# Two layers of attention and feed-forward: a new order of the work, unread products on TensorE, expert choice in PSUM, two more table switches, and 2 KB pieces for x and the result

## The chip, the cores and the metric

One core of one Trainium2 chip. The metric is the device time of one execution in microseconds (us), the median of three runs. PE is TensorE, DVE VectorE, ACT ScalarE, POOL GpSimd, SP the engine that issues most DMAs.

## What is computed

x has 2 batches of 1024 tokens of 128 elements, float32. Cut to what matters:

```
xn = layernorm(x)
# layer 0
s  = softmax((xn Wq^T)(xn Wk^T)^T) * NORM_FACT @ (xn Wv^T)      # per batch, 1024 keys
h  = layernorm(xn) * gamma + beta
g  = silu(xn + 0.5 * (silu(h @ dequant(fc1) + fc1_bias) @ dequant(fc2) + fc2_bias))
x  = x + s * g
xn = layernorm(x)
# layer 1
s  = out_proj(softmax over the 2 batches of q.k per head, 16 heads of 8, on v)
logits = xn @ router ; w = softmax of the top 2 of 8 experts
gate, up = xn @ gate_up[e] + bias ; act = (clip(up) + 1) * min(gate, 7) * sigmoid(1.702 * gate)
g  = silu(sum over e of w[e] * (act @ down[e] + down_bias[e]))
x  = x + s * g
```

The attention of layer 1 is over the two tokens at the same place of the two batches, and that of layer 0 takes all keys of a batch, so that the order of the tokens inside a batch is free as long as both batches have the same.

## The kernel before, in words

The 2048 tokens are 16 tiles of 128 (index t) and 4 chunks of 512 (index c); chunks 0 and 1 are batch 0. Every engine has a queue of calls written out by hand, one call a line, at the end of its block. An engine runs its queue in order and stops at each `wait_ge`. The PE queue gives with each call the semaphores that free its PSUM bank; tables at the top (`X_BANK`, `LOGIT_PAIR`, `GATE_BANK`, `USE_BANK` and others) say which of the 8 banks a call writes. PSUM holds nothing else, so that order and banks belong together. Products that need more than float16 are made from two float16 halves, `hi` and `lo`: three matmuls (`three`, L1648 to L1650) for one product.

**Layer 0, per chunk.** DVE makes the statistics of x (`row_statistics`, `moments`, `variances`), POOL the power −0.5 (`roots`), DVE `first_norm`. PE transposes (`x_columns`, `h_columns`), ACT and DVE split the columns into halves (`x_hi`, `x_lo`, `h_columns`, `h_hi`; POOL `h_lo`). PE makes the keys (`k_columns`) and `values`, and the feed-forward `fc1`, after which ACT applies Silu (`hidden_rows`, L774, four a chunk), and `fc2`. `ffn_out`, `half_tanh` and `twice_silu` make the gate of the chunk.

**Attention of layer 0, per tile t.** PE `logit` (six matmuls of 512 columns), DVE `row_max`, ACT `exp` (L794), ACT `row_hi` (two halves, L803) and DVE or POOL `row_lo`, as `LOWS_BY_POOL` says. SP turns the two float16 rows by DMA transpose (`turn_by_dma`, L328 to L336, issues at L335), PE multiplies by the values (`weighted`, L1736, 24 matmuls of 128 columns), DVE `gated_rows` and POOL `residual` finish the rows of x. The turned rows have two buffers, `pT_hi[:, j]` and `pT_lo[:, j]` with j = t % 2, so a transpose for tile t waits until `weighted(t-2)` is done:

```
sp.wait_ge(row_hi_ready, 2 * (t + 1))
if landed is rows_lo_in:
    lows_ready(sp, t)
if t >= 2:
    sp.wait_ge(o_done, t - 1)
sp.dma_start_transpose(...)
```

`row_hi` and `row_lo` of tile t wait in turn for the transposes of tile t−2 to land.

**Tables of ACT.** Silu stands in one table, Exp and Tanh in another. `exp_table` (L779) and `silu_table` run one small activation, which brings an ACT_TABLE_LOAD. Before, all sixteen `hidden_rows` come ahead of `exp_table`, and the table is loaded once in mid-kernel; `silu_table` isn't called.

**Layer 1.** POOL `root` and POOL or ACT `norm` (as `NORMS_BY_POOL` says) make the normed rows, `layer1_columns` turns and splits them. `fill` covers the small products: router, q, dk, dv, v1, headsum, out, and `weights`, the transposes of the expert weights. DVE chooses two experts a token with `read_logits`, `top` (twice) and `weights_of_two`, on SBUF tiles of 8 tiles x 8 experts. The work in bulk is 32 pairs (expert e of chunk c, n = 8c + e): `gate_side(n)` and `up_side(n)` of three matmuls of 512 columns each, on them DVE `clip_gate`, ACT `gate_tanh`, DVE `gated`, ACT `below_top` and `above_bottom`, DVE `product`; POOL `weigh(n)` multiplies by the expert's weight, which SP spreads over the partitions by DMA (`spread_weights`), and PE `down_side(n)` sums in float32. `finish`, `gate_columns`, `gate_rows`, `turn_back`, `last_rows` and SP's `store_rows` end a chunk; the last chunk ends in two halves.

x comes in with token 128t + p on partition p, in four DMAs of 256 KB made of 512-byte pieces (L318); the result goes out the same way (L356, L432).

Of the kernel before, what the change touches and what calls it, by code (L numbers as in the profile page):

```python
# [8 lines left out]
P = 128  # L9
# [33 lines left out]
def build(nc, x, w0, w1s, vecs, q1, q2, s2, b2, gup, down, db, out):  # L43
# [6 lines left out]
    x_rows = x.rearrange("(t p) d -> p t d", p=P)  # L50
    out_rows = out.rearrange("(t p) d -> p t d", p=P)

    ctx = ExitStack()
    with ctx:
# [91 lines left out]
        def quad(*halves):  # L146
# [38 lines left out]
        def thirds(*parts):  # L185
# [27 lines left out]
        UP_BANK = (BANK[5], BANK[6], BANK[5], BANK[4], BANK[0], BANK[1], BANK[4], BANK[3], BANK[5], BANK[4],
            BANK[3], BANK[5], BANK[6], BANK[2], BANK[1], BANK[4], BANK[4], BANK[1], BANK[7], BANK[3], BANK[6],
            BANK[4], BANK[5], BANK[1], BANK[0], BANK[5], BANK[1], BANK[2], BANK[4], BANK[2], BANK[6], BANK[7])
        SUM_BANK = (BANK[7], BANK[0], BANK[7], BANK[1])
        BACK_BANK = (BANK[6], BANK[6], BANK[0], BANK[4], BANK[2])
        USE_BANK = {("columns", 0): BANK[5], ("columns", 1): BANK[1], ("columns", 2): BANK[6],
            ("columns", 3): BANK[0], ("router", 0): BANK[1], ("q", 0, 0): BANK[3], ("weights", 0): BANK[5],
            ("weights", 1): BANK[7], ("v1", 0): BANK[5], ("dk", 0): BANK[6], ("dv", 0): BANK[7],  # L220
            ("headsum", 0, 0): BANK[6], ("router", 1): BANK[4], ("dk", 1): BANK[3], ("dv", 1): BANK[5],
            ("weights", 2): BANK[1], ("weights", 3): BANK[3], ("q", 0, 1): BANK[2], ("q", 1, 0): BANK[1],
            ("q", 1, 1): BANK[2], ("headsum", 0, 1): BANK[3], ("headsum", 1, 0): BANK[1],
            ("headsum", 1, 1): BANK[6], ("v1", 1): BANK[1], ("out", 0, 0): BANK[6], ("out", 0, 1): BANK[1],
            ("out", 1, 0): BANK[2], ("out", 1, 1): BANK[2]}
# [1863 lines left out]
```

## Time and profile before

| | us |
|---|---|
| median of 3 runs | 199.57 |
| lowest, highest | 199.31, 200.17 |
| the profiled execution, its own time | 200.0 |
| its span, first to last instruction | 198.3 |
| PE busy | 173.8 |
| DVE busy | 153.4 |
| ACT busy | 145.3 |
| POOL busy | 133.4 |

Busy times are of the span. The rest of the execution's time, 1.7 us, lies around the span. Matmuls overlap in the records: one of 512 float16 columns is shown as 0.38 us where the next starts 0.22 us later, so rates are read from the starts of neighbours.

### The profile page before, as it was taken

The page shows a single profiled execution, that of the slowest core. Times are in us where ns is not written, and L with a number is a line of the kernel's source. Part 1 is how long each engine was busy: PE and PEld are TensorE (multiplying, and loading weights), DVE is VectorE, ACT ScalarE, POOL GpSimd, SP SyncE. Part 2 cuts the span into 40 slices and gives each one's busy share as a digit, 9 for nine tenths or more (in the row PEclk, how much of TensorE's full clock was granted, in tenths as well). Part 3 has the DMA queues.
Part 4 walks back from the last instruction along what each step waited for, and adds up shares of the span by engine and source line. Part 5 has one row for each costly group of instructions (what it writes and reads, how often), then busy time and mean ns, then how long its engine had stood idle before and what let it go on. Part 6 is the DMA issues. An engine that isn't in the chain of part 4 may idle for free.

```text
span 198.3 us, 3731 instructions
## 1 busy us (share of the span) xinstructions
PE 173.8 (88%) x1150; PEld 102.3 (52%) x1150; DVE 153.4 (77%) x354; ACT 145.3 (73%) x256; POOL 133.4 (67%) x161
## 2 busy tenths in 40 slices
PE   1276899999988997959987999999999999999981
PEld 1142875867659854838646544454444444454430
DVE  0886597159767786966969979889997999399954
ACT  4154689998749586855799997987459977997910
POOL 2689138895843997996475689775364799448940
PEclk9999999999999999997999999999999999999999
DMA  6980000008898587793984154453225333033621
GB/s 180 301 321 2 0 0 3 0 9 159 155 124 155 107 152 135 147 145 67 131 150 82 38 203 139 121 143 102 66 52 197 107 112 119 3 107 109 188 74 53
DMA packets 44069, 22.10 MB, mean 111 GB/s; under 512 B 34762, under 2 KB 39154, under 8 KB 43922
## 3 DMA queue, kind: packets, MB, share of 16 engines
q1 hardware_dynamic: 43618, 21.40, 47.2%
q10 hardware_dynamic: 432, 0.47, 0.9%
q8 instruction: 9, 0.15, 0.3%
q14 instruction: 10, 0.08, 0.1%
HBM read 12.36 MB, written 1.11 MB: 68 GB/s over the span
## 4 chain that ended last, share of the span: by engine, by line
PE 52%; DMA 17%; ACT 10%; DVE 8%; POOL 5%; issue 4%; SPq 2%; POOLq 1%; DVEq 0%; ACTq 0%
PE PAIR L1783 13%; DMA pT_lo<-qk_lo 9%; PE PAIR L1648 7%; PE PAIR L1649 6%; PE PAIR L1650 6%; DMA pT_hi<-qk_hi 6%; PE PAIR L1736 4%; PE PAIR L1654 3%; DVE neg_max L1204 2%; DMA x_sb<-x 2%; PE PAIR L1711 2%; PE PAIR L1835 2%; ACT probs L794 2%; SPq L335 2%; PE PAIR L1801 1%
## 5 line engine op out<-in xcount | busy, mean ns | idle before, releaser
L1783 PE MATMUL PAIR<-hT,down_sb 128*128 128x512 f32 x62 | 31.5, 600 | 0.2 <-POOL hT L571 0.2
L563 POOL TENSOR_TENSOR qk_lo<-probs,qk_hi 128x512 f16<-128x512 f32 x21 | 25.2, 1215 | 8.7 <-DMA pT_lo<-qk_lo 5.7
L1736 PE MATMUL PAIR<-v_hi,pT_hi 128*128 128x128 f16 x128 | 23.1, 223 | 7.6 <-DMA pT_lo<-qk_lo 7.6
L571 POOL TENSOR_TENSOR hT<-yT,gate 128x512 f32<-128x512 f32 x16 | 20.2, 1273 | 8.4 <-PE PAIR L1783 2.7
L803 ACT CAST qk_hi<-probs 128x512 f16<-128x512 f32 x32 | 18.2, 617 | 8.9 <-DMA pT_hi<-qk_hi 8.7
L1648 PE MATMUL PAIR<-x1T_hi,gup_hi 128*128 128x512 f16 x64 | 24.5, 383 | 0.2 <-DVE yT L1304 0.2
L1649 PE MATMUL PAIR<-x1T_lo,gup_hi 128*128 128x512 f16 x64 | 24.4, 381 | 0.0
L1297 DVE TENSOR_SCALAR gate<-PAIR,vecs_sb 128x512 f32<-128x512 f32 x32 | 23.4, 742 | 1.1 <-PE PAIR L1650 0.4
L1650 PE MATMUL PAIR<-x1T_hi,gup_lo 128*128 128x512 f16 x64 | 24.3, 379 | 0.0
L1304 DVE SCALAR_TENSOR_TENSOR yT<-PAIR,gate 128x512 f32<-128x512 f32 x32 | 21.6, 682 | 3.0 <-ACT PAIR L821 2.4
L1736 PE MATMUL PAIR<-v_hi,pT_lo 128*128 128x128 f16 x128 | 23.2, 224 | 0.0
L1736 PE MATMUL PAIR<-v_lo,pT_hi 128*128 128x128 f16 x128 | 23.1, 223 | 0.0
L831 ACT ACTIVATE x_sb<-PAIR,up_room 128x512 f32<-128x512 f32 x32 | 21.0, 676 | 2.7 <-PE PAIR L1650 2.5
L821 ACT ACTIVATE PAIR<-gate 128x512 f32<-128x512 f32 x32 | 18.8, 593 | 5.5 <-DVE gate L1297 5.3
L836 ACT ACTIVATE PAIR<-x_sb,up_span 128x512 f32<-128x512 f32 x32 | 21.4, 685 | 0.3
L794 ACT ACTIVATE probs<-PAIR,neg_max 128x1024 f32<-128x1024 f32 x16 | 17.8, 1111 | 5.0 <-DVE neg_max L1204 4.9
L1204 DVE TENSOR_REDUCE neg_max<-PAIR 128x1 f32<-128x1024 f32 x16 | 19.2, 1213 | 0.7 <-PE PAIR L1650 0.7
L1736 PEld LDWEIGHTS PAIR<-v_hi,pT_hi 128*128 128x128 f16 x128 | 12.8, 100 | 11.1 <-issue 8.5
L1783 PEld LDWEIGHTS PAIR<-hT,down_sb 128*128 128x128 f32 x62 | 11.0, 190 | 7.0 <-issue 3.1
L571 POOL TENSOR_TENSOR hT<-spare,x_sb 128x512 f32<-128x512 f32 x8 | 10.2, 1273 | 5.7 <-DVE spare L1312 2.9
L1736 PEld LDWEIGHTS PAIR<-v_lo,pT_hi 128*128 128x128 f16 x128 | 12.8, 100 | 1.1
L1736 PEld LDWEIGHTS PAIR<-v_hi,pT_lo 128*128 128x128 f16 x128 | 12.8, 100 | 0.0
(209 smaller groups left out, 446.4 us busy)
## 6 DMA issues: line engine op xcount, KB each, us to landing
gate<-halved_dram SPq DMA_DIRECT2D x16, 256.0 KB, 3.3
x_sb<-halved_dram SPq DMA_DIRECT2D x16, 256.0 KB, 3.3
x_sb<-x SPq DMA_DIRECT2D x4, 256.0 KB, 4.9
gup_sb<-gup SPq DMA_DIRECT2D x1, 1024.0 KB
out<-hz SPq DMA_DIRECT2D x3, 256.0 KB, 2.3
down_sb<-down SPq DMA_DIRECT2D x1, 512.0 KB
w_sb<-w1s SPq DMA_DIRECT2D x1, 260.0 KB
q_sb<-q ACTq DMA_DIRECT2D x1, 256.0 KB, 4.7
```

The lines of the kernel that those rows point to most:

```text
L563: g.tensor_tensor(prow_lo[j][:, r], probs[:, j, r], prow_hi[j][:, r], ALU.subtract).then_inc(row_lo_pool, 1)
L571: g.tensor_tensor(actw[:, n % 2, :], act32[n % 4], wb_slots[n % SLOTS], ALU.mult).then_inc(actw_ready, 1)
L794: a.activation(probs[:, j, :], LOGIT_PAIR[t][:, :], ACT.Exp, bias=neg_max[:, ds(t, 1)], accum_out=row_sum[:, ds(t, 1)]).then_inc(exp_done, 1)
L836: a.activation(UP_BANK[n], u_b[:, n % 2, :], ACT.Relu, scale=-1.0, bias=up_span[:, :]).then_inc(uc_ready, 1)
L1204: v.tensor_reduce(neg_max[:, ds(t, 1)], LOGIT_PAIR[t][:, :], AX.X, ALU.max, negate=True).then_inc(max_ready, 1)
L1297: v.tensor_scalar(g_c[:, n % 2, :], GATE_BANK[n], vecs_sb[:, GB + e:GB + e + 1], LIMIT, ALU.add, ALU.min).then_inc(gc_ready, 1)
L1304: v.scalar_tensor_tensor(glu[:, n % 2, :], GATE_BANK[n], 1.0, g_c[:, n % 2, :], ALU.add, ALU.mult).then_inc(glu_ready, 1)
L1648: mm(o, l_hi, r_hi, start=True, stop=False)
L1649: mm(o, l_hi, r_lo, start=False, stop=False)
L1650: return mm(o, l_lo, r_hi, start=False, stop=True)
L1736: ins = mm(O_BANK[t][:, 0:P], l[:, j, at], r[:, vt, :], start=(m == 0 and n == 0), stop=(m == BT - 1 and n == 2))
L1783: mm(SUM_BANK[c], down_sb[:, e, :], actw[:, n % 2, :], start=(e == 0), stop=(e == EXPERTS - 1)).then_inc(down_done, 1)
```

## The change

1. **Order.** The queues of PE, ACT, DVE and POOL are written in another order, with other banks, other tables `LOWS_BY_POOL` and `NORMS_BY_POOL`, and other waits for banks. The attention of batch 0 starts when chunks 0 and 1 have their keys, values and hidden rows. Chunks 2 and 3 get their columns, keys, values and hidden rows between `exp(6)` and `exp(7)` or just ahead of it. ACT therefore calls `silu_table` and `exp_table` once more each. In layer 1 most of q and v1 and dk come earlier, dv and all `headsum` later; SP issues `store_rows(0)` and `(1)` one weight later.
2. **Unread products.** `keep_busy(n)` puts n products of `ident` by `ident` (float32, 128 columns) into bank 7; nobody reads them. There are 29, all before `h_columns(1)`.
3. **Expert choice in PSUM.** The logits are no longer copied to SBUF. They and most of the scratch of `top` and `weights_of_two` lie in the router's own bank; two copies become additions that don't depend on each other.
4. **Variances.** `layer1_variances` leaves DVE, `root` on POOL does the addition of EPS itself.
5. **Pieces of 2 KB.** Partition p of chunk c holds the tokens 512c + 4p to 512c + 4p + 3, for x and for the result. All else is the same on permuted tokens.

```diff
-    x_rows = x.rearrange("(t p) d -> p t d", p=P)
-    out_rows = out.rearrange("(t p) d -> p t d", p=P)
+    x_rows = x.rearrange("(c p t) d -> p c t d", p=P, t=CT)
+    out_rows = out.rearrange("(c p t) d -> p c t d", p=P, t=CT)
...
-        LOWS_BY_POOL = (1, 1, 2, 2, 1, 1, 0, 1, 2, 1, 2, 0, 1, 2, 2, 2)
+        LOWS_BY_POOL = (1, 1, 0, 2, 1, 0, 1, 0, 1, 2, 1, 1, 2, 2, 1, 2)
...
             def root(n):
                 r = slice(n * CT, (n + 1) * CT)
-                pool.wait_ge(seed_ready, n + 1)
+                pool.wait_ge(moments1_ready, n + 1)
+                link(g.tensor_scalar(rs1_arg[:, r], mv1[:, r, 1], EPS, None, ALU.add))
...
-            def read_logits(b):
-                dve.wait_ge(use_done, use_count("router", b))
-                v.tensor_copy(logits[:, :, :], USE_BANK["router", b][:, 0:BT * EXPERTS]
-                              .rearrange("p (t e) -> p t e", e=EXPERTS)).then_inc(use_dve, 1)
+            def in_router_bank(b):
+                n = BT * EXPERTS
+                tiles = [USE_BANK["router", b][:, k * n:(k + 1) * n].rearrange("p (t e) -> p t e", e=EXPERTS)
+                         for k in range(5)]
+                small = [USE_BANK["router", b][:, 5 * n + k * BT:5 * n + (k + 1) * BT] for k in range(3)]
+                return tiles, small
...
-                link(v.tensor_tensor(w, first[:, :, :], second[:, :, :], ALU.add))
-                v.tensor_copy(again, w)
-                link(v.tensor_copy(wrow16[:, :, :], w))
+                v.tensor_tensor(w, first_w, second_w[:, :, :], ALU.add)
+                v.tensor_tensor(again, first_w, second_w[:, :, :], ALU.add)
+                link(v.tensor_tensor(wrow16[:, :, :], first_w, second_w[:, :, :], ALU.add))
...
+            def keep_busy(n):
+                for _ in range(n):
+                    mm(WARM_BANK[:, 0:P], ident[:, :], ident[:, :], start=True, stop=True)
...
+            pe.wait_ge(consts_ready, 1)
+            keep_busy(4)
             attention_weights()
+            keep_busy(14)
             x_columns(0)
+            keep_busy(5)
             h_columns(0)
+            keep_busy(2)
             k_columns(0)
             values(0)
...
+            keep_busy(1)
+            x_columns(1)
+            keep_busy(3)
+            h_columns(1)
+            k_columns(1)
+            values(1, (A_lo_ready, 1))
+            fc1(0, 0, (xt_lo_ready, 1))
+            fc1(0, 1, (h32_ready, 1))
+            logit(0, (v_lo_ready, 1), (xt_lo_ready, 2))
...
+            fc1(2, 3, (exp_done, 7))
+            h_columns(3, (gate0_ready, 2))
+            weighted(4, (o_read, 4))
+            k_columns(3, (h32_ready, 4))
+            values(2, (y_ready, 9))
+            values(3, (o_read, 5))
+            weighted(5, (y_ready, 10))
+            fc1(3, 0, (k_lo_ready, 4))
```

The three places of the queues of which the prediction speaks follow. In the rows L is the line in the file the queue belongs to, xN repeats a row.

**PE, the first rows.** Before:

```order
L1660 MATMUL PAIR<-w_sb 128x128
L1654 MATMUL PAIR<-ident,xn 128x128 x4
L1654 MATMUL PAIR<-ident,hz 128x128 x4
L1648 MATMUL PAIR<-xT_hi,A_hi 128x512
L1649 MATMUL PAIR<-xT_lo,A_hi 128x512
L1650 MATMUL PAIR<-xT_hi,A_lo 128x512
```

and now:

```order
L1659 MATMUL PAIR<-ident 128x128 x4
L1654 MATMUL PAIR<-w_sb 128x128
L1659 MATMUL PAIR<-ident 128x128 x14
L1648 MATMUL PAIR<-ident,xn 128x128 x4
L1659 MATMUL PAIR<-ident 128x128 x5
L1648 MATMUL PAIR<-ident,hz 128x128 x4
L1659 MATMUL PAIR<-ident 128x128 x2
L1642 MATMUL PAIR<-xT_hi,A_hi 128x512
```

The rows L1659 are the unread products (`PAIR<-ident`); L1654 is now the product of the attention weights and L1648 the transposes. They stand ahead of and between the first transposes, and PE begins on them as soon as `ident` is there.

**ACT, from the second chunk's hidden rows to the first rows of attention.** Before, from the seventh of the sixteen `hidden_rows` on (L774; the names on the left are the buffers of the four chunks: yT, x1T, halved, gup):

```order
L774 ACTIVATE x1T_lo<-PAIR,vecs_sb 128x512
L768 ACTIVATE v_hi<-PAIR 128x512
L774 ACTIVATE x1T_lo<-PAIR,vecs_sb 128x512
L750 CAST xT_hi<-PAIR 128x512
L774 ACTIVATE halved<-PAIR,vecs_sb 128x512 x4
L774 ACTIVATE gup_hi<-PAIR,vecs_sb 128x512 x2
L768 ACTIVATE v_hi<-PAIR 128x512
L774 ACTIVATE gup_lo<-PAIR,vecs_sb 128x512 x2
L779 ACT_TABLE_LOAD
L779 ACTIVATE scratch_act<-scratch 128x1
L794 ACTIVATE probs,row_sum<-PAIR,neg_max 128x1024
L786 ACTIVATE PAIR<-u 128x512
```

and now, from `values_hi(1)` on:

```order
L766 ACTIVATE v_hi<-PAIR 128x512
L772 ACTIVATE yT<-PAIR,vecs_sb 128x512 x4
L772 ACTIVATE x1T_hi<-PAIR,vecs_sb 128x512 x2
L772 ACTIVATE x1T_lo<-PAIR,vecs_sb 128x512 x2
L777 ACT_TABLE_LOAD
L777 ACTIVATE scratch_act<-scratch 128x1
L792 ACTIVATE probs,row_sum<-PAIR,neg_max 128x1024
L801 CAST qk_hi<-probs 128x512 x2
```

Only the hidden rows of yT and x1T, chunks 0 and 1, are left ahead of the table load (L777) and the first `exp` (L792).

**ACT, between `exp(6)` and `exp(7)`.** Before, from `exp(5)` on:

```order
L794 ACTIVATE probs,row_sum<-PAIR,neg_max 128x1024
L803 CAST qk_hi<-probs 128x512 x2
L794 ACTIVATE probs,row_sum<-PAIR,neg_max 128x1024
L763 CAST kT_hi<-PAIR 128x512 x2
L794 ACTIVATE probs,row_sum<-PAIR,neg_max 128x1024
L803 CAST qk_hi<-probs 128x512 x4
L786 ACTIVATE PAIR<-u 128x512
L816 ACTIVATE xn<-hz,x_bias,rs 128x128 x2
```

and now, from `exp(6)` on:

```order
L792 ACTIVATE probs,row_sum<-PAIR,neg_max 128x1024
L780 ACT_TABLE_LOAD
L780 ACTIVATE scratch_act<-scratch 128x1
L801 CAST qk_hi<-probs 128x512 x2
L756 ACTIVATE hT<-PAIR,vecs_sb 128x512
L772 ACTIVATE halved<-PAIR,vecs_sb 128x512 x2
L761 CAST kT_hi<-PAIR 128x512
L766 ACTIVATE v_hi<-PAIR 128x512 x2
L772 ACTIVATE halved<-PAIR,vecs_sb 128x512 x2
L772 ACTIVATE gup_hi<-PAIR,vecs_sb 128x512 x2
L772 ACTIVATE gup_lo<-PAIR,vecs_sb 128x512 x2
L777 ACT_TABLE_LOAD
```

The hidden rows of halved and gup, one `h_columns` and two `values_hi`, which stood ahead of the attention, have moved in between, with a table load on either side. Behind the last row shown come the small activation of that load, `exp(7)` and `exp(8)`.

## Rows read from the trace of the kernel before

**Rows 1.** The page's first part: busy us, share of the span, instructions.

```profile
span 198.3 us, 3731 instructions
PE 173.8 (88%) x1150; PEld 102.3 (52%) x1150; DVE 153.4 (77%) x354; ACT 145.3 (73%) x256; POOL 133.4 (67%) x161
```

**Rows 2.** Busy us by stretch: us, engines (instructions), PEclk, DMA share, GB/s.

```profile
0.00:8.86 8.86, 0.80 (x2) 0.50 (x2) 3.35 (x19) 2.05 (x4) 3.48 (x11) 1.00 0.82 237
8.86:43.18 34.32, 30.63 (x202) 20.95 (x203) 22.17 (x69) 26.76 (x46) 25.10 (x38) 1.00 0.16 56
43.18:108.98 65.80, 58.08 (x599) 42.59 (x598) 51.98 (x126) 49.18 (x90) 46.69 (x61) 0.97 0.80 129
108.98:189.25 80.27, 80.27 (x338) 36.47 (x337) 71.50 (x132) 66.67 (x116) 56.85 (x53) 1.00 0.37 113
189.25:198.30 9.05, 4.02 (x15) 1.78 (x13) 4.44 (x12) 0.60 (x1) 1.27 (x1) 0.96 0.21 58
```

**Rows 3.** Timeline of ACT, then the chain before the first `exp`: start us, us.

```profile
17.93 2.48 ACT L774 ACTIVATE yT<-PAIR,vecs_sb 128x512 f32<-128x512 f32 x3 [2.15 <-PE PAIR L1702]
39.02 1.28 ACT L779 ACT_TABLE_LOAD   x1
40.42 1.10 ACT L794 ACTIVATE probs<-PAIR,neg_max 128x1024 f32<-128x1024 f32 x1
...
31.51 0.49 ACT v_hi L768
33.14 2.69 ACT halved L774 x4
```

**Rows 4.** Timeline of SP's queue: the first and the sixteenth high transpose.

```profile
43.18 1.37 SPq L335 DMA_TRANSPOSE pT_hi<-qk_hi  x1
102.23 1.23 SPq L335 DMA_TRANSPOSE pT_hi<-qk_hi  x1
```

**Rows 5.** The chain in attention: two landings, a `weighted`; then PE's longest wait.

```profile
82.66 5.28 DMA pT_lo<-qk_lo
103.98 3.36 DMA pT_lo<-qk_lo
107.48 1.50 PE PAIR L1736 x24
...
88.08 0.22 PE L1736 MATMUL PAIR<-v_hi,pT_hi 128*128 128x128 f16 x1 [2.46 <-DMA pT_lo<-qk_lo]
```

**Rows 6.** Timeline of PE: first transposes, neighbours in `fc1`, one `fc2`.

```profile
8.89 1.09 PE L1654 MATMUL PAIR<-ident,xn 128*128 128x128 f32 x4 [4.18 <-DVE xn L1145]
...
17.26 0.63 PE L1702 MATMUL PAIR<-hT_lo,fc_int 128*128 128x512 f16 x1
17.69 0.63 PE L1701 MATMUL PAIR<-hT_hi,fc_int 128*128 128x512 f16 x1
21.75 3.81 PE L1711 MATMUL PAIR<-fc_w,yT 128*128 128x128 f32 x32 [0.52 <-ACT yT L774]
28.94 0.38 PE L1702 MATMUL PAIR<-hT_lo,fc_int 128*128 128x512 f16 x1
29.15 0.38 PE L1701 MATMUL PAIR<-hT_hi,fc_int 128*128 128x512 f16 x1
```

**Rows 7.** DMA issues: KB each, median us from issue to landing.

```profile
x_sb<-x SPq DMA_DIRECT2D x4, 256.0 KB, 4.9
q_sb<-q ACTq DMA_DIRECT2D x1, 256.0 KB, 4.7
w_sb<-w ACTq DMA_DIRECT2D x1, 192.0 KB, 3.1
out<-hz SPq DMA_DIRECT2D x2, 128.0 KB, 1.9
```

**Rows 8.** Groups by line: busy us, mean ns of one, idle before.

```profile
L1254 DVE COPY logits<-PAIR 128x64 f32<-128x64 f32 x2 | 0.4, 217 | 0.0
L550 POOL TENSOR_SCALAR x_bias<-newt 128x4 f32<-128x4 f32 x4 | 1.0, 242 | 0.4
```

More of the change, by code:

```diff
@@ L213, in build @@
[L213 to L225, printed above, removed]
@@ L1110, in _ @@
             gate_tanh(31)
+            read_use("out", 1, 1)
             finish(3)
@@ L1889, in _ @@
[L1889 to L1892 removed]
+            keep_busy(1)
+            x_columns(1)
+            keep_busy(3)
+            h_columns(1)
+            k_columns(1)
[3 more added lines that the diff above has]
+            logit(0, (v_lo_ready, 1), (xt_lo_ready, 2))
+            fc1(0, 2, (k_lo_ready, 1))
@@ new lines, in _ @@
+            fc1(0, 3, (h32_ready, 2))
+            logit(1, (v_lo_ready, 2), (y_ready, 1))
+            fc1(1, 0, (k_lo_ready, 2))
+            fc1(1, 1, (y_ready, 2))
+            fc1(1, 2, (y_ready, 3))
+            fc1(1, 3, (y_ready, 4))
+            fc2(0, (y_ready, 5))
+            logit(2, (y_ready, 7))
+            fc2(1, (y_ready, 8))
+            logit(3, (exp_done, 1))
+            logit(4, (exp_done, 2))
+            logit(5, (exp_done, 3))
+            weighted(0, (gate0_ready, 1))
@@ new lines, in _ @@
+            x_columns(2, (exp_done, 4))
+            x_columns(3, (exp_done, 4))
+            weighted(1, (o_read, 1))
+            h_columns(2, (exp_done, 5))
+            k_columns(2, (exp_done, 5))
+            logit(6, (xt_lo_ready, 4))
+            weighted(2, (o_read, 2))
+            logit(7, (exp_done, 6))
+            weighted(3, (h32_ready, 3))
+            fc1(2, 0, (k_lo_ready, 3))
+            fc1(2, 1, (o_read, 3))
+            fc1(2, 2, (exp_done, 7))
+            fc1(2, 3, (exp_done, 7))
@@ new lines, in _ @@
+            h_columns(3, (gate0_ready, 2))
[5 more added lines that the diff above has]
+            fc1(3, 0, (k_lo_ready, 4))
+            fc1(3, 1, (y_ready, 11))
+            fc1(3, 2, (v_lo_ready, 3))
+            fc1(3, 3, (y_ready, 12))
+            logit(8, (y_ready, 13), (o_read, 6))
+            logit(9, (v_lo_ready, 4), (y_ready, 15))
+            weighted(6, (y_ready, 14))
@@ new lines, in _ @@
+            layer1_columns(0, (exp_done, 11))
+            fc2(3, (exp_done, 11))
+            weighted(8, (o_read, 8))
+            weighted(9, (gate0_ready, 3))
+            logit(13, (exp_done, 12))
+            logit(14, (exp_done, 13))
+            layer1_columns(1, (x1t_lo, 1))
+            logit(15, (o_read, 10))
+            weighted(10, (gate0_ready, 4))
+            fill(("router", 0), (x1t_lo, 2))
+            weighted(11, (exp_done, 14))
+            up_side(0, (exp_done, 14))
+            gate_side(0, (o_read, 11))
```

1045 lines of the change are left out of this document (493 added, 552 removed).

## The prediction

> **What bounds the kernel now.** I read the engines' totals first, then a table of busy time by stretch, then the timelines of ACT, SP and PE inside the stretches, and the chain last.
>
> The totals say PE: 173.8 us of 198.3 [rows 1]. The stretches say where the other 24.5 us are [rows 2]. From 108.98, where the last `weighted` ends, to 189.25 PE has not one idle moment (80.27 of 80.27). Idle are the start (PE works 0.80 of 8.86), the stretch to the first transpose (30.63 of 34.32), the attention of layer 0 (58.08 of 65.80) and the tail (4.02 of 9.05). So a gain must come from before 108.98, or from the tail, and the question is when the last `weighted` ends and how much PE work is then left.
>
> Two things set that end. First, ACT: it runs all sixteen `hidden_rows`, from 17.93 on, then the table load at 39.02, and the first `exp` starts at 40.42 [rows 3]. Second, the transposes. The first is issued at 43.18, the sixteenth high one at 102.23 [rows 4]: 59.05 us for 15 tiles, 3.94 us a tile. The stretch's DMA share is 0.80 [rows 2], not full; the pace comes from the loop over two buffers: issue high and low, wait 3.4 to 5.3 us for the landing, 1.5 us of `weighted`, and only then issue for tile t+2 [rows 5]. PE waits for it, up to 2.46 us at once [rows 5].
>
> **The change, part by part.** The sum is for the profiled execution, span 198.3, own time 200.0; the median of the runs is 199.57, and what I take off the span I take off the median.
>
> *Attention starts before chunks 2 and 3 have their feed-forward (the three table switches).* Ahead of the first `exp` ACT now has eight hidden rows instead of sixteen. The first hidden row starts at 17.93 and they follow one another at 0.67 (four in 2.69) [rows 3]. After the change: 17.93, plus eight at 0.67 (5.4), plus the four evictions of chunk 1 that now stand ahead (`v_hi` takes 0.49 of the chain; with one longer, 2.1), plus the table load 1.3, is 26.7. I add 0.8 for the low half of chunk 1, which POOL makes behind two more operations: first `exp` at 27.5, at most 30. The first transpose followed the first `exp` by 2.76 with a tanh of 0.59 between; that tanh now comes later: 29.7. So attention starts 13.5 us sooner.
>
> At the old pace the last `weighted` would end at 29.7 + 59.05 + 6.75 (from 102.23 to 108.98) = 95.5. PE allows that, barely: from the first `logit` at about 18.5 to the last `weighted` the new order holds 16 logits of 1.29, 16 `weighted` of 1.34, four `fc2` of 3.58, 6.0 of `fc1`, 2.6 of keys and values, 2.6 of transposes and 6.3 of router, weights, query, gates and ups, 73.9 us at the warm spacing of 0.215 for 512 columns [rows 6]: not before 92.4.
>
> But the feed-forward of chunks 2 and 3 now stands between `exp(6)` and `exp(7)`: eight hidden rows 5.4, two table loads 2.6, four evictions 2.1, together 10.1 us in which no new tile is exponentiated. Two tiles are under way then; one tile's period (3.9) hides part of it. I take +6.2, between 0 (PE and DMA have a backlog of three tiles) and 10.1 (none). Last `weighted` at 101.7.
>
> Here the Trainium skill speaks against the change: "ScalarE: Activation LUTs", "What ACT_TABLE_LOAD costs", puts a switch at 1.28 us plus a drain of about 1.38 and wants all of one set done before switching. The load is 1.28 in the trace, but the first `exp` starts 1.40 after the load's start [rows 3], so I see no drain ahead of it; by the page the two extra switches would make the sum 2.8 us longer.
>
> *Behind the last `weighted`.* Before, 89.3 us (198.3 − 108.98). The new order leaves 29 gates and 29 ups there instead of 27 and 27, four times 0.65, and takes the two `weights` turns (0.88) ahead: +1.7, so 91.0. PE was saturated there, DVE busy 71.50 and ACT 66.67 of 80.27 [rows 2], so both keep up.
>
> *Unread products.* 29 products of `ident` by `ident`. PE is slow at the start: 512 columns every 0.43 us at 17.26, every 0.21 at 28.94 [rows 6], 1.2 against 2.4 GHz, although the granted clock reads 1.00 in both [rows 2]. It was slow through the pauses of the start and is fast once it works without them. Gain: the slow matmuls before 17.93 are 5.7 us, so at most 2.8, but most lie beside ACT and DVE. Cost: sixteen such products took 3.81 at full clock [rows 6], so 0.22 each, 0.45 slow; fourteen after `attention_weights` (ends near 4.4) reach to 10.6 if PE stays slow, and the first transposes could start at 8.89 [rows 6]: up to 1.8 late. If it warms near 7 they end at 8.9. I take 0, from −2.8 to +1.8.
>
> *Pieces of 2 KB.* A chunk of x lands in 4.9 us; other loads, of 1.5 and of 2 KB pieces, take 3.1 and 4.7 [rows 7]. Bounds at the start −1.8 (were the first chunk as fast as the 3.1) to 0, and −0.5 to 0 on the last store (1.9 now). I take −0.3 for both.
>
> *Experts in PSUM; variances to POOL.* DVE loses two copies of 0.22 and four smaller operations, about 1 us; POOL gains four of the size of its 0.24 row [rows 8]. DVE idles 13.8 us in attention and 8.8 behind it [rows 2], so this is 0; if DVE were the bound, −1.
>
> Sum: −13.5 + 6.2 + 1.7 − 0.3 = −5.9. Span 192.4, median **193.7**.
>
> **Rivals.**
> - *The silu block is hidden.* PE has other work queued and the backlog of transposes covers it: 6.2 less, 187.5. For: ACT is busy only 49.18 of 65.80 now. Against: the loop over two buffers makes up nothing lost. If PE runs to its floor of 92.4 besides, 184.4.
> - *The loop gets slower, slower than before.* `weighted(5)` stands in PE's queue ahead of `fc1(3)`, and `weighted(7)` to `weighted(9)` around `fc2(2)` and `fc2(3)` of 3.58 each. If each `weighted` finds PE in such work, o_done comes later, so does the issue for tile t+2, and ACT's `row_hi` behind it. The gain is gone once the tile period rises from 3.94 by 0.4 us; at 0.6 more it is +9.0: 202.7. For: from the first `logit` to the last `weighted` the new order asks of PE 73.9 us, and, its calls counted at the means of the trace, of ACT and DVE over 60 each. Against: the work is there when PE would wait.
> - *The products don't warm PE but delay it:* +1.8 to the start and no clock: 195.5 to 196.
> - *A switch costs its drain* (no row shows one): the ACT operation after each extra load starts 1.4 us later, +2.8: 196.5. The page named above says so.
> - *Nothing changes within 0.5%:* block fully paid (10.1) and 0.15 a tile slower: 199.8.
>
> **How the numbers follow.** Forecast 0.50 (190 to 197), block hidden 0.19, slower loop 0.15, products that delay 0.06, drain 0.04, no change 0.06. A measurement of this kernel tells about 0.5%, 1 us, from nothing. Faster: 0.50 + 0.19 + 0.06 + 0.04 = 0.79; same 0.06; slower 0.15. The range goes from 186.5, which leaves out only the floor of PE, to 199.5, which leaves out the slower loop: some 2 in 10.
>
> **What would show it.** First `exp` near 27.5 and first transpose near 29.7; a hole of 10 to 13 us between `exp(6)` and `exp(7)` with two loads of 1.28 in it and transposes resuming near 62; a pace near 3.9 us in both halves; the last `weighted` near 101.7; then PE without idle for some 82 us and the same tail. PE's matmuls at 0.215 before 10 us and its first transposes at 8.9 or a little later show the products. The forecast is wrong if the first transpose comes after 32, if the tile period outside the hole passes 4.3, or if PE, DVE or ACT idles for over 2 us between the last `weighted` and the tail. It is wrong on the other side if the hole in the transposes is under 6 us.

## The result and the profile after

| us | before | after |
|---|---|---|
| median (4 runs each) | 199.44 | 194.35 |
| lowest, highest | 198.44, 200.17 | 194.10, 194.85 |
| span of the profiled execution | 198.3 | 192.6 |
| first transpose issued | 43.18 | 31.08 |
| last `weighted` ends | 108.98 | 101.68 |
| from there to the end | 89.3 | 90.9 |

The ratio is 0.975, with a 95% interval of 0.970 to 0.980: 5.1 us faster, 194.35 where 193.7 was forecast. In the longer comparisons below the kernel before is less steady: 195.4 to 199.9 us in 39 runs. Its shortest two read a mean granted clock of 1.00, most others 0.98 to 0.99, but one of 198.95 reads 1.00 too, so the clock alone doesn't set its time. Medians there are of all runs, while every ratio leaves out executions more than 1.5% above the fastest of the same kernel in their job: for the changed kernel run again the medians are 4.0 us apart (198.48 and 194.50), and the ratio is 0.989 (0.982 to 0.996), a gain of 2.1 us. So the gain is 2 to 5 us, by which runs of the kernel before it is held against; the time of the changed kernel itself is steady.

First the page's head and the table of busy time by stretch of the kernel after, with the columns of [rows 1, 2]: start, up to the first transpose, attention of layer 0, layer 1, tail.

```profile
span 192.6 us, 3849 instructions
PE 177.7 (92%) x1208; PEld 108.5 (56%) x1208; DVE 158.4 (82%) x351; ACT 148.3 (77%) x259; POOL 131.9 (68%) x163
...
0.00:10.21 10.21, 7.83 (x39) 7.54 (x40) 5.29 (x30) 3.54 (x8) 4.93 (x12) 1.00 0.74 212
10.21:31.08 20.87, 18.84 (x140) 13.40 (x139) 18.81 (x47) 14.55 (x24) 12.89 (x10) 1.00 0.22 88
31.08:101.68 70.60, 65.25 (x681) 48.75 (x680) 57.49 (x136) 61.42 (x112) 54.06 (x86) 1.00 0.75 121
101.68:183.50 81.82, 81.31 (x343) 36.86 (x341) 72.27 (x129) 67.11 (x116) 58.65 (x56) 1.00 0.37 113
183.50:192.60 9.10, 4.44 (x15) 1.93 (x13) 4.51 (x11) 1.66 (x3) 1.39 (x2) 0.87 0.10 34
```

The stretch before the first transpose has shrunk by 12.1 us; attention now holds more PE work, the feed-forward of two chunks, and takes 4.8 us longer. Behind it PE is nearly as full as before (0.5 us idle, before none). The tail is the same.

The timeline of SP's queue in the kernel after: high transposes of tiles 0, 6, 7 and 15.

```profile
31.08 1.32 SPq L334 DMA_TRANSPOSE pT_hi<-qk_hi  x1
...
53.86 1.23 SPq L334 DMA_TRANSPOSE pT_hi<-qk_hi  x1
...
65.18 1.23 SPq L334 DMA_TRANSPOSE pT_hi<-qk_hi  x1
...
95.18 1.28 SPq L334 DMA_TRANSPOSE pT_hi<-qk_hi  x1
```

Six tiles in 22.78 us (3.80 a tile), a hole of 11.3, eight tiles in 30.00 (3.75 a tile). All 15 periods take 64.1 us, 5.05 more than before [rows 4].

ACT in the kernel after, around the two edges of the hole (`halved` and `gup` are hidden rows of chunks 2 and 3), and the table load ahead of the first `exp`:

```profile
27.30 1.28 ACT L777 ACT_TABLE_LOAD   x1
28.59 0.20 ACT L777 ACTIVATE scratch_act<-scratch 128x1 f32<-128x1 f32 x1
28.70 1.10 ACT L792 ACTIVATE probs<-PAIR,neg_max 128x1024 f32<-128x1024 f32 x1
...
49.61 1.28 ACT L780 ACT_TABLE_LOAD   x1
50.91 0.20 ACT L780 ACTIVATE scratch_act<-scratch 128x1 f32<-128x1 f32 x1
51.02 1.12 ACT L801 CAST qk_hi<-probs 128x512 f16<-128x512 f32 x2
...
60.44 1.28 ACT L777 ACT_TABLE_LOAD   x1
61.74 0.20 ACT L777 ACTIVATE scratch_act<-scratch 128x1 f32<-128x1 f32 x1
61.85 1.10 ACT L792 ACTIVATE probs<-PAIR,neg_max 128x1024 f32<-128x1024 f32 x1
```

Every load takes 1.28 and the next operation of substance starts 1.40 or 1.41 us after the load's start, as before [rows 3].

By this trace alone the forecast looks right term by term. The experiments say otherwise about where the gain comes from.

### The profile page after: what moved, and what is told of

Its sections match the earlier page's. It is cut to its first block, busy times and chain, and to the rows that moved or that the text cites. A ratio compares the mean times of both kernels' runs of the same rounds, so it can differ in the third digit from the quotient of the medians.

```text
span 192.6 us, 3849 instructions
## 1 busy us (share of the span) xinstructions
PE 177.7 (92%) x1208; PEld 108.5 (56%) x1208; DVE 158.4 (82%) x351; ACT 148.3 (77%) x259; POOL 131.9 (68%) x163
## 3 DMA queue, kind: packets, MB, share of 16 engines
HBM read 12.36 MB, written 1.11 MB: 70 GB/s over the span
## 4 chain that ended last, share of the span: by engine, by line
PE 53%; DMA 14%; ACT 14%; DVE 7%; issue 6%; SPq 4%; POOL 1%; ACTq 0%; DVEq 0%
PE PAIR L1780 14%; DMA pT_hi<-qk_hi 8%; PE PAIR L1642 8%; PE PAIR L1644 7%; PE PAIR L1643 7%; ACT probs L792 4%; SPq L334 4%; DMA pT_lo<-qk_lo 4%; ACT qk_hi L801 3%; PE PAIR L1659 3%; DMA w_sb<-w 2%; PE PAIR L1832 2%; DVE hz L1156 2%; PE PAIR L1733 2%; PE PAIR L1648 1%
## 5 line engine op out<-in xcount | busy, mean ns | idle before, releaser
L563 POOL TENSOR_TENSOR qk_lo<-probs,qk_hi 128x512 f16<-128x512 f32 x18 | 21.3, 1196 | 11.5 <-ACT qk_hi L801 6.3
L1733 PE MATMUL PAIR<-v_hi,pT_hi 128*128 128x128 f16 x128 | 22.2, 219 | 4.4 <-DMA pT_lo<-qk_lo 4.3
L1733 PE MATMUL PAIR<-v_hi,pT_lo 128*128 128x128 f16 x128 | 22.3, 219 | 0.0
L1733 PE MATMUL PAIR<-v_lo,pT_hi 128*128 128x128 f16 x128 | 22.2, 219 | 0.0
L792 ACT ACTIVATE probs<-PAIR,neg_max 128x1024 f32<-128x1024 f32 x16 | 17.8, 1111 | 0.9 <-DVE qk_lo L1216 0.5
L1309 DVE SCALAR_TENSOR_TENSOR yT<-PAIR,yT 128x512 f32<-128x512 f32 x16 | 10.9, 684 | 1.9 <-ACT PAIR L834 1.3
```

The source lines that it names most:

```text
L563: g.tensor_tensor(prow_lo[j][:, r], probs[:, j, r], prow_hi[j][:, r], ALU.subtract).then_inc(row_lo_pool, 1)
L792: a.activation(probs[:, j, :], LOGIT_PAIR[t][:, :], ACT.Exp, bias=neg_max[:, ds(t, 1)], accum_out=row_sum[:, ds(t, 1)]).then_inc(exp_done, 1)
L1733: ins = mm(O_BANK[t][:, 0:P], l[:, j, at], r[:, vt, :], start=(m == 0 and n == 0), stop=(m == BT - 1 and n == 2))
```

## The experiments

All kernels ran in three jobs of four, each job on another chip. The kernel before had a median of 198.71, 198.48 and 198.45 us in the three, so medians are compared across jobs; the ratio to the kernel before in the same job stands with each.

**Control: the changed kernel again.**

> The changed kernel itself once more, beside the single undoings, so that small differences have a control on the same chip. It should give 194.1 to 195.0 us with a span of 192.6 to 193.3, first transpose at 31.1 and last weighted at 101.7. If it gives over 195.3, the 0.8 to 1.1 us by which the kernels without products and with 512-byte pieces stood above the changed one are not told from nothing.

194.50 us (193.87 to 195.01). In its profiled execution the first transpose came at 31.88. The single undoings below are held against 194.5; differences under about 1 us are weak.

**Without the unread products.** The six calls go:

```diff
-            keep_busy(4)
             attention_weights()
-            keep_busy(14)
             x_columns(0)
...
```

> The changed kernel without its 29 unread products. In its trace fourteen of them end at 10.37 us, and the first x transposes wait for them from about 8.1 on; PE is at 0.22 us per 512 columns from 12.6 on instead of about 20. Theory A (the products cost 2.1 us in front and give back about as much by the faster clock, no term of their own): within 1 us of the changed kernel, ratio to before 0.970 to 0.980, first exp at 27.5 to 30. Theory B (the faster clock is what brought the attention forward): slower by over 2 us, ratio above 0.985, first exp after 31. Theory C (the products only delay): faster by 1 to 2 us, ratio below 0.970.

195.11 us (193.91 to 196.98), ratio 0.985 (0.978 to 0.992): 0.6 us above the control, within the spread. Timelines of PE at the first transposes, first this kernel's, then the changed kernel's:

```profile
8.09 1.12 PE L1648 MATMUL PAIR<-ident,xn 128*128 128x128 f32 x4 [2.96 <-DVE xn L1144]
...
11.54 0.58 PE L1642 MATMUL PAIR<-xT_hi,A_hi 128*128 128x512 f16 x1 [0.17 <-DVE xT_lo L1170]
```

```profile
5.04 5.34 PE L1659 MATMUL PAIR<-ident 128*128 128x128 f32 x28
10.21 0.60 PE L1648 MATMUL PAIR<-ident,xn 128*128 128x128 f32 x4
...
12.64 0.38 PE L1642 MATMUL PAIR<-xT_hi,A_hi 128*128 128x512 f16 x1
```

With the products PE is at its upper level when the real work comes (0.38 against 0.58 for the first matmul of 512 columns), but the work comes 2.1 us later in this execution, since the fourteen products were still running. Both effects that the prediction named, delay and faster clock, are there. In seven other profiled executions with all the products the first transposes started between 8.25 and 9.73.

**Seven products in place of fourteen.**

```diff
-            keep_busy(14)
+            keep_busy(7)
```

> Seven products instead of fourteen ahead of the first x transposes. Theory A: those transposes start 1.2 to 2.1 us sooner (near 8.4 instead of 10.2), PE is fast from about 9 to 10 on all the same, first exp about 0.5 to 1.5 us sooner than 28.7, time 0.5 to 1.5 us less, ratio 0.967 to 0.973. Theory B: PE stays slow for longer, first exp no sooner, ratio 0.975 or more.

195.24 us (194.19 to 195.99), ratio 0.986 (0.980 to 0.992). The first transposes start at 7.97, but the granted clock is 0.83 from 10 to 20 us, and the first `exp` at 29.16 is 0.46 later than in the changed kernel. No gain from fewer products, against theory A. The low clock can't be put down to the seven products that are gone: the control, with all of them, reads 0.88 from 10 to 20 us and has its first `exp` at 29.50.

**512-byte pieces.**

```diff
-    x_rows = x.rearrange("(c p t) d -> p c t d", p=P, t=CT)
+    x_rows = x.rearrange("(c t p) d -> p c t d", p=P, t=CT)
...
```

> The changed kernel with x and the result in 512-byte pieces again. The first chunk of x landed at 4.24 with 2 KB pieces and at 4.74 before, the last store is the same size. Theory A (my term, 0.3, with the start hidden by the fourteen products that end at 10.37): 0 to 0.5 us slower, ratio 0.974 to 0.979. Theory B (the chunks' landing is on the path): 0.5 to 1.2 us slower.

195.46 us (194.49 to 196.67), ratio 0.987 (0.981 to 0.994): 1.0 above the control. DVE's first statistics start at 4.92 instead of 4.24, and x takes 5.2 us from issue to landing (median) instead of 4.1. That is a delay of 0.7 us at the head of the startup chain. Over all traces the first statistics start at 4.50 to 4.92 with 512-byte pieces and at 3.81 to 4.24 with 2 KB. For the pieces I had taken 0.3.

**Expert choice in SBUF, all else as changed.** One copy and another home for the same operations:

```diff
-                tiles = [USE_BANK["router", b][:, k * n:(k + 1) * n]...
+                tiles = [choice[:, k * n:(k + 1) * n]...
...
+                    link(v.tensor_copy(lg, USE_BANK["router", b][:, 0:BT * EXPERTS]...
```

> The changed kernel with the expert choice on an SBUF tile, with one more copy of 0.2 us per batch; order and banks stay. Theory A (DVE has slack there): within 0.5 us of the changed kernel, ratio 0.972 to 0.978; DVE rows of top get 0.02 to 0.05 us longer or shorter. Theory B (the DVE queue is the bound in the late attention): slower by 0.5 us or more.

198.42 us (195.59 to 199.06, 12 runs), ratio 0.998 (0.993 to 1.003). This single part is worth 3.9 us by medians and 3.1 by the means of the runs that the ratios keep (197.53 against 194.48), the largest single step in the new order. The prediction had it at 0, at most 1. DVE and POOL in the second choice of this kernel show why (two views, one of each engine):

```profile
131.90 0.22 DVE L1267 TENSOR_REDUCE best<-choice 128x8 f32<-128x64 f32 x1
132.15 1.15 DVE L1268 TENSOR_TENSOR second<-choice,best 128x64 f32<-128x64 f32 x1
...
135.49 0.23 DVE L1280 TENSOR_TENSOR choice<-first,choice 128x64 f32<-128x64 f32 x1
135.63 1.30 DVE L1281 TENSOR_TENSOR second_w<-second,choice 128x64 f32<-128x64 f32 x1
...
137.49 1.27 DVE L1288 TENSOR_TENSOR wrow<-wrow 128x64 f32<-128x64 f32 x1
```

```profile
132.06 1.16 POOL L591 TENSOR_TENSOR qk_lo<-kT_lo,qk_hi 128x512 f16<-128x512 f32 x1 [3.88 <-ACT qk_hi L878]
...
135.49 1.35 POOL L572 TENSOR_TENSOR hT<-spare,x_sb 128x512 f32<-128x512 f32 x1 [0.67 <-PE PAIR L1783]
137.43 1.26 POOL L572 TENSOR_TENSOR hT<-s_sb,x_sb 128x512 f32<-128x512 f32 x1 [0.58 <-PE PAIR L1783]
```

An operation on 64 columns that takes 0.22 us takes 1.15, 1.30 and 1.27, and each of the three ends within 0.1 us of the end of the POOL instruction beside it: 132.15 + 1.15 = 133.30 against 132.06 + 1.16 = 133.22. The same operations in the changed kernel, where one operand lies in PSUM:

```profile
133.26 0.23 DVE L1277 TENSOR_TENSOR PAIR<-first,PAIR 128x64 f32<-128x64 f32 x1
133.39 0.21 DVE L1278 TENSOR_TENSOR second_w<-second,PAIR 128x64 f32<-128x64 f32 x1
...
133.91 0.21 DVE L1284 TENSOR_TENSOR wrow<-PAIR,second_w 128x64 f16<-128x64 f32 x1
134.16 0.44 DVE L1285 TENSOR_TENSOR wrow<-wrow 128x64 f32<-128x64 f32 x1
```

```profile
133.25 1.28 POOL L571 TENSOR_TENSOR hT<-spare,x_sb 128x512 f32<-128x512 f32 x1 [0.37 <-PE PAIR L1780]
```

Beside a POOL instruction of 1.28 us, operations of DVE with one PSUM operand take 0.21; the one that has two SBUF operands, `wrow<-wrow`, is held until POOL ends at 134.53. The Trainium skill, "SBUF — State Buffer", section "SBUF: two separate sides", states this: VectorE and GpSimd share a pair of SBUF ports. A VectorE operation in a two-port mode, or one with two SBUF inputs beside a GpSimd instruction that reads SBUF, has to have the pair to itself, and the loser waits for the whole instruction of the other. By that rule, the trace agrees, 1.15 to 1.30 against 0.22.

The traces also bound it. I take every DVE TENSOR_TENSOR that starts in a running POOL instruction with at least 0.15 us of it left beyond its own shortest time. In the fourteen traces of this case all 35 with both inputs in SBUF beside a POOL TENSOR_TENSOR of 256 or 512 columns (`gup_lo`, `hT`, `qk_lo`) are held to its end, and none of 134 with an input in PSUM, whatever POOL runs. But beside POOL's power (`rs`, 4 or 8 columns, up to 1.67 us) none of 14 with both inputs in SBUF is held, nor are two beside a TENSOR_SCALAR of 128 columns (`xn`): in this kernel's first choice `wrow<-choice,second_w` at 98.56 and `wrow<-wrow` at 98.82 take 0.22 each inside a POOL `rs` from 98.43 to 99.54. A DVE TENSOR_REDUCE, with one input, isn't held either: 0.22 at 88.45, inside a POOL `gup_lo` from 88.29 to 88.96.

DVE's busy time rises by 4.6 us, and behind the last `weighted` PE waits 2.7 us for DVE where it waited 0.5 in the changed kernel, by the timeline of PE in the kernel with the choice in SBUF:

```profile
134.19 1.13 PE L1783 MATMUL PAIR<-hT,down_sb 128*128 128x512 f32 x2 [0.81 <-DVE s_sb L1312]
138.91 0.38 PE L1645 MATMUL PAIR<-x1T_hi,gup_hi 128*128 128x512 f16 x1 [1.66 <-DVE wrow L1288]
```

The last `weighted` ends at 103.3, 1.6 later than in the changed kernel, and from there to the end it takes 93.5 us (196.8 − 103.3) against 90.9. The edit also adds a copy of 0.22 in each batch; that is too small for the difference.

**The order alone.** The changed kernel without products, with 512-byte pieces and the choice in SBUF: what is left is the order, the table switches and the variances.

> The order, the table switches and the variances alone: no products, 512-byte pieces, expert choice in SBUF. Theory A (the prediction's sum: the order carries nearly all, the three small parts 0.3 us): 194.7 us. Theory B (each part is worth what its single undoing showed, 0.8 and 1.1 at the start and 4.1 for the choice): 200.3 us, no gain over the kernel before. Between them, if the two parts at the start hide each other: 199.2 us.

201.14 us (198.34 to 202.39), ratio 1.019 (1.007 to 1.030): the order alone makes the kernel **slower**. Theory A, which was my prediction's, falls; theory B, 200.3, is nearest. The three stretches of its profile, split at its first transpose and 0.16 us ahead of the end of its last `weighted`:

```profile
0.00:32.20 32.20, 20.85 (x119) 13.71 (x120) 24.09 (x76) 17.87 (x31) 17.80 (x21) 0.95 0.40 124
32.20:105.65 73.45, 64.72 (x679) 48.49 (x678) 59.39 (x137) 61.07 (x112) 54.58 (x86) 1.00 0.73 116
105.65:190.30 84.65, 82.00 (x345) 36.98 (x343) 74.33 (x130) 67.32 (x116) 58.34 (x55) 1.00 0.36 110
```

The attention does start 11.0 us sooner than before, but it then takes 7.65 us longer (73.45 against 65.80), with 8.7 us of PE idle, and what is behind it takes 4.4 more (93.75 against 89.3), with 2.65 us of PE idle where before there was none [rows 2]. The 11.0 us are given back with 1.1 on top. Its transposes go at 3.78 and 3.90 us a tile around a hole of 13.1 (high transposes at 54.89 and 68.02), so it is the hole and the part behind that cost, not the pace. The long hole goes with the missing products and not with the order: in the two kernels without them it is 13.1 and 12.9 us (the single undoing above), in the changed kernel, its control and the other three undoings of the first job 11.3 (11.9 to 12.1 in the three variants below that move POOL's work or add buffers). Without them ACT waits in the block for PE's `fc1(3)`, here 2.07 us (in the other 1.89), as `weighted(5)` stands ahead of it and its low transpose is issued 2.54 us behind the high one in both kernels, against 1.39 and 1.53 in the changed kernel and its control:

```profile
60.48 1.45 ACT L773 ACTIVATE gup_hi<-PAIR,vecs_sb 128x512 f32<-128x512 f32 x2 [2.07 <-PE PAIR L1702]
```

Why products of the first 14 us should bring that transpose forward is open.

**The start alone, on the order before.** 25 unread products and 2 KB pieces added to the kernel before:

```diff
+            pe.wait_ge(consts_ready, 1)
+            keep_busy(4)
             attention_weights()
+            keep_busy(14)
             x_columns(0)
...
```

> The kernel before with the two edits of the start alone: 25 unread products and 2 KB pieces. Theory A (start parts are worth the same in every order, what their undoing cost in the new one, 0.6 + 1.0): 1.6 us faster than before. Theory B (worth something only where the attention of layer 0 starts off the columns of chunk 1): 0 to 0.5. By the prediction's terms: 0.3 us faster.

195.79 us (193.96 to 197.57), ratio 0.988 (0.982 to 0.995): 2.7 us. In the new order the same two parts are worth 201.14 − 198.42 = 2.7 as well, so theory A's idea holds (the same in both orders) at a larger size. The single undoings give 0.6 and 1.0. The stretches of this profile, split at 43 and 103.7 us:

```profile
0.00:43.00 43.00, 36.73 (x258) 27.70 (x259) 27.47 (x88) 29.21 (x50) 29.08 (x48) 0.96 0.29 93
43.00:103.70 60.70, 56.39 (x595) 40.57 (x594) 52.12 (x125) 48.51 (x90) 46.25 (x62) 1.00 0.86 140
103.70:183.80 80.10, 80.10 (x339) 36.49 (x337) 71.35 (x132) 66.66 (x116) 56.48 (x52) 1.00 0.36 113
```

The first transpose comes only 0.6 us sooner than before (42.62); what shrinks is the attention, 60.70 us against 65.80, at a granted clock of 1.00 instead of 0.97 and with 4.0 us of PE waiting for landings instead of 7.6. How two edits of the first 10 us do that is not settled. These are two profiled executions, and the prediction's view had the 0.97 in it without my pricing it: the kernel before reads 0.50 from 88.4 to 91.8, right behind PE's longest wait [rows 5], and 1.00 around it, which costs at most 1.7 us of the 5.1.

**No extra table switches.** Hidden rows of chunks 2 and 3 through Tanh, so Silu of these chunks is left out:

```diff
-                a.activation(hidden[c][f], FC1_BANK[FB * c + f], ACT.Silu,
+                a.activation(hidden[c][f], FC1_BANK[FB * c + f], ACT.Silu if c < 2 else ACT.Tanh,
...
-            silu_table()
...
-            exp_table()
```

> The hidden rows of chunks 2 and 3 use Tanh in place of Silu, so that the two extra table loads go; Silu of these two chunks is left out. Theory A (a load of 1.28 and its small activation of 0.12, without a drain): 2.8 us of ACT less in the block, hi(7) issued 2.8 us sooner, at 62.4, end of the kernel sooner by 1.4 to 2.8: 191.6 to 193.0 us. Theory B (each load also drains ACT by 1.4): 5.6 us less in the block, 188.8 us. Theory C (PE's work between the first logit and the last weighted is the bound, ACT's block hidden): at most 0.5 us less, 193.9.

195.41 us (192.76 to 197.16), ratio 0.988 (0.975 to 1.000): not told from the control. The profiled execution, its shortest, has a hole of 9.8 us between the high transposes of tiles 6 and 7 instead of 11.3, and a span of 191.0. So taking 2.8 us off ACT shortens the hole by 1.5; the rest waits for other things. Over all 15 periods 0.7 of that is left (63.4 us against 64.1).

**Two extra switches on the kernel before.** Nothing but the two small activations, ahead of `exp(7)`:

```diff
+            silu_table()
...
+            exp_table()
             exp(7)
```

> The kernel before with two more table switches and nothing else: a Silu and an Exp activation of one column each between exp(6) and exp(7). Theory A (a load of 1.28 and 0.12 for its small activation, no drain): 2.8 us more of ACT there, and the next exp starts 2.8 us later against its neighbours; the time is 0 to 2.8 us more than before, 1.4 us if the loop of transposes hides half. Theory B (each load also drains ACT by about 1.4): 5.6 us more of ACT, 2.8 to 5.6 us more in all. The trace tells them apart by the time from each load's start to the next operation's start: 1.40 by A, 2.8 by B.

201.62 us (199.27 to 203.29), ratio 1.016 (1.009 to 1.023): 3.2 us slower, above theory A's 0 to 2.8, though the interval (1.8 to 4.6) holds its upper end and much of B's. The timeline of ACT decides on the drain:

```profile
60.01 1.28 ACT L783 ACT_TABLE_LOAD   x1
...
61.42 1.05 ACT L764 CAST kT_hi<-PAIR 128x512 f16<-128x512 f32 x2
62.49 1.28 ACT L780 ACT_TABLE_LOAD   x1
...
63.89 1.10 ACT L795 ACTIVATE probs<-PAIR,neg_max 128x1024 f32<-128x1024 f32 x1
```

Again 1.41 and 1.40 from a load's start to the next work, and the loads start at most 0.1 us behind the operation ahead. There is no drain in any of them. A switch costs 1.4 us of ACT. By the medians all of two seem to be paid in the middle of attention, but where isn't shown: in the profiled execution, the shortest, the 15 periods take 59.4 us, 0.4 more than before.

**POOL out of DVE's way at the start.** DVE makes the second norms of chunk 1 (`hz`, L1156) while POOL runs `h_lo(0)` and the residual's product:

```profile
14.20 3.24 DVE L1156 TENSOR_SCALAR hz<-x_sb,mv,rs 128x128 f32<-128x128 f32 x4
```

```profile
14.37 1.19 POOL L482 TENSOR_TENSOR hT_lo<-hT,hT_hi 128x512 f16<-128x512 f32 x1 [2.15 <-DVE hT_hi L1175]
15.52 1.26 POOL L488 TENSOR_TENSOR xnb<-xn,b_sb 128x512 f32<-128x512 f32 x1
```

```profile
17.49 0.66 PE L1648 MATMUL PAIR<-ident,hz 128*128 128x128 f32 x4 [1.99 <-DVE hz L1156]
```

Four that take 0.34 each alone take 3.24 together (0.34 the shortest, 1.30 the longest), and PE waits 1.99 for the last. The edit lets POOL do `fc2_integers` and `h_lo(1)` before `residual_of_ffn(0)`:

```diff
-            residual_of_ffn(0)
             fc2_integers()
             h_lo(1)
+            residual_of_ffn(0)
```

> POOL makes the conversion of fc2 and the low half of h of chunk 1 ahead of the residual of chunk 0, so that other instructions of POOL stand beside DVE's second norms of chunk 1 (3.24 us for four that take 0.34 each alone). Theory A (a DVE instruction that has only SBUF operands is held until POOL's running instruction ends): the four take again about 3 us, only beside other POOL rows, and where h_lo(1) comes sooner the first exp is up to 0.5 sooner; time 194.0 to 194.9. Theory B (the four were held by their wait for POOL's root alone): about 1.4 us, first exp at 27.5, time 193.2.

193.00 us (192.66 to 193.59), ratio 0.982 (0.976 to 0.989). All six executions lie below all six of the control. The four norms:

```profile
12.84 2.27 DVE L1156 TENSOR_SCALAR hz<-x_sb,mv,rs 128x128 f32<-128x128 f32 x4
```

The number is theory B's (193.2); the norms take 2.27, between B's 1.4 and A's 3. By A's mechanism one of the four is still held, 1.18 us, beside POOL's `h_lo(0)` (13.01 to 14.20), but the POOL row that now stands beside the others, `fc_w` (a TENSOR_SCALAR, 14.17 to 15.67), doesn't hold them to its end: they take 0.65 and 0.34.

The first `exp` starts at 26.37, 2.33 sooner than in the changed kernel's first trace: 1.36 because the norms start sooner in this execution (12.84 against 14.20) and 0.97 because they are shorter. From the end of the norms to the first `exp` it takes 11.26 us in both, and in the two others with all the products and a granted clock of 1.00 from 10 to 30 us. In the control it takes 12.80, as in three more whose clock also falls to 0.50 in that stretch (in the control from 17.5 to 20.9, after 3.5 us of which PE worked 1.34). So this fall of the clock at the start costs 1.54 us. The six executions of this kernel read a mean clock of 0.993 to 1.000 and the control's 0.985 to 0.995; how much of the 1.5 us is the norms and how much the clock isn't separated.

**Three buffers for the turned rows.**

```diff
-        pT_hi = sb("pT_hi", [P, 2, KEYS], f16)
+        pT_hi = sb("pT_hi", [P, 3, KEYS], f16)
...
-                if t >= 2:
-                    sp.wait_ge(o_done, t - 1)
+                if t >= 3:
+                    sp.wait_ge(o_done, t - 2)
```

> The changed kernel with three buffers for the turned rows instead of two: a transpose waits for weighted(t-3). Theory A (the prediction's: the loop issue, landing, weighted over two buffers sets the pace): the pace falls from 3.75 us a tile towards 2.9, the busy time of ACT and DVE a tile, and the time falls by up to 4 us until PE's work is the bound, 190.5 to 192.5 us. Theory B (PE's work between first logit and last weighted sets it, with 5.4 of 70.6 us idle): pace the same within 0.15 us a tile, time 193.5 to 194.5 us.

192.37 us (192.20 to 192.85), ratio 0.974 (0.970 to 0.979): 2.1 us off the control. From the first to the sixteenth high transpose it takes 61.45 us instead of 64.1; the pace is 3.64 and 3.47 us a tile on the two sides of the hole. The attention stretch, and the one behind it:

```profile
31.25:99.18 67.93, 64.99 (x678) 48.37 (x678) 56.38 (x136) 60.37 (x111) 53.41 (x84) 1.00 0.76 126
99.18:181.40 82.22, 81.59 (x342) 36.88 (x341) 72.25 (x130) 67.74 (x117) 59.40 (x57) 1.00 0.37 113
```

The loop over two buffers did set part of the pace, 0.2 to 0.3 us a tile. PE is then close to being the bound: 2.9 us of idle are left in attention, from 5.4.

**Both, the version to keep.** POOL's order and three buffers.

> POOL's order of the start as in the version at 193.0 us, and three buffers for the turned rows as well. If the two add: 193.0 less what three buffers give alone (up to 3.8 us by theory A, at most 0.7 by theory B): 189.2 to 192.3. The second norms of chunk 1 should again take about 2.3 us instead of 3.2, and the first exp start at 26.4 to 27.5.

191.60 us (190.12 to 192.27), ratio 0.969 (0.964 to 0.974): 2.9 us below the control, 6.9 below the kernel before. They add to less than their sum (1.5 + 2.1), and the first `exp`, at 25.85 + 1.40 = 27.3 by its table load, came where expected.

## Why the prediction was right in its number and wrong in its reason

The time, the sign and most of the forecast marks came out. The sum did so by errors that cancel, which is luck. By medians, one way from the kernel before to the changed one:

| step | us | change | forecast |
|---|---|---|---|
| kernel before (same job as the next) | 198.48 | | |
| order, switches, variances | 201.14 | +2.7 | −5.6 |
| + products and 2 KB pieces | 198.42 | −2.7 | −0.3 |
| + expert choice in PSUM | 194.50 | −3.9 | 0 |

By the means of the runs that the ratios keep the steps are +3.6, −2.7 and −3.1 (196.55, 200.18, 197.53, 194.48). The other way leads over the start alone: 198.45 to 195.79 (−2.7), and from there to 194.50 with the order and the choice together, −1.3 where −5.6 was forecast. Over a kernel with the start alone, the new order with its choice in PSUM thus gains about 1 us, hardly told from nothing.

- **Attention starts sooner: right, 1.4 us too early.** First transpose at 31.08, not 29.7. ACT's first hidden row begins at 20.12, not 17.93. In PE's new queue `fc1(0, 0)` stands behind `h_columns(1)`, and that waited for the second norms of chunk 1, which POOL held up; I had carried 17.93 over from an order in which `fc1(0, 0)` stood ahead of it.
- **The silu block: right.** The hole was 11.3 us (10 to 13 forecast) and the 15 periods cost 5.05 more, forecast 6.2, against the one profiled execution of the kernel before; with the start alone the old order's 15 periods take 54.7 us, and against those the new one's cost 9.4. That difference of 4.4 is about what the −5.6 lacks on the way over the start alone (−1.3). The last `weighted` ended at 101.68, forecast 101.7, as the errors nearly cancelled (+1.38, −1.15, and −0.25 for the stretch behind the sixteenth transpose); the transposes resumed at 65.18, not near 62.
- **Behind it: right with the choice in PSUM only.** 90.9 us against 91.0. With the choice in SBUF it is 93.5. I wrote that DVE's idle time covers the four operations and copies; that compared busy times and did not ask which operand sat where. The rows of the kernel before had the clue, though not in my list: its `gap` took 666 ns on average for 8 columns where its neighbours took 220. Before, the choice mostly fell where POOL was idle: only that row (1.17 us) and `wden` (0.71) of the second batch are held. The new order puts it beside POOL's work. So, by the traces, the order creates the cost that the third part then removes, and the two are one change; no run has the choice in PSUM on the old order, which would show it. **This is the step that failed:** "Experts in PSUM; variances to POOL ... so this is 0".
- **Unread products 0, pieces −0.3: mis-sized.** Together −2.7 on either order. Of this 0.7 is seen as x landing sooner and the clock of the first matmuls is seen; the rest lies in the attention, in the old order in shorter waits for landings and in the new one in the hole, and its cause stays open. The bounds −2.8 and −1.8 held it.
- **Pace by the loop over two buffers: right in part.** A third buffer gave 2.65 us over 15 tiles and left PE 2.9 us of idle in attention.
- **Rivals.** The drain didn't occur: the LUT page of the Trainium skill ("ScalarE: Activation LUTs", "What ACT_TABLE_LOAD costs") adds about 1.38 to the load; more than ten loads in these traces show 1.40 to 1.41 from start to next work, the load of 1.28 in it. The slower loop, the case on the other side, didn't occur: outside the hole the pace was 3.75 to 3.80 us a tile, in the order alone 3.78 to 3.90, never above the 3.94 of before. The order alone did end on that side, by its profile for three smaller reasons against my −5.6 (+1.1 came out): the start 2.5 us later than forecast (32.20 against 29.7), the 15 periods 1.75 longer (67.0 us, 7.95 over before, against 6.2), with a hole 1.8 us longer than the changed kernel's, and 2.75 more behind the last `weighted` (4.45 against 1.7), where the held choice is. A fourth, −0.3, is in the stretch behind the sixteenth transpose.

## What to carry to other kernels

Before counting an edit of VectorE's operands as free, list which of its two-input operations have both inputs in SBUF and what GpSimd runs at that moment: beside a large TENSOR_TENSOR of GpSimd such an operation costs the rest of that instruction, not its own length, and one operand in PSUM frees it. A new order moves these meetings; look for groups whose mean is far above the shortest of the same shape. And when a change has several parts, a matching total and matching milestones don't show that each part earned its share: only the order alone, on the chip, showed that the part I gave nearly all the gain to had none by itself.

## What the runs showed that I had not expected

- DVE against POOL: 64-column operations of 0.22 us took 1.15 to 1.30 beside a POOL instruction; a 128x128 `hz` of 0.34 took up to 1.30. Beside POOL's power of 1.11 us, or with one input in PSUM, the 64-column operations took their 0.22.
- The granted clock fell to 0.50 for a while between 16 and 23 us in seven of the fourteen profiled executions, six of them with unread products and one without. In the kernels with all the products it cost 1.54 us where the whole of it lay between the second norms of chunk 1 and the first `exp`.
- The kernel before has a spread of 4.5 us (195.4 to 199.9, 39 runs) and the changed one with three buffers of 0.65 (192.20 to 192.85, 6 runs). The two executions of the kernel before at a clock of 1.00 in one job took 195.4. In its profiled execution the clock falls in the attention stretch, where PE is idle for 7.7 of 65.8 us [rows 2]; in the changed kernel's, with 5.4 of 70.6 idle, it reads 1.00. But the order alone, with 8.7 of 73.45 idle, reads 1.00 there too, so the idle share doesn't decide it. Whether a denser attention buys steadiness was not tested by itself.
